# Scores 13 steps behind the maxima, attention's constants made in earlier stages, and blocks that end without a GpSimd drain

**Trace summary.** How to read it: one execution, slowest core, us unless ns; L and a number is a source line. 1 busy time by engine, 2 the same in 40 slices (tenths; PEclk the granted TensorE clock), 3 DMA queues, 4 the chain that set the end, 5 groups by cost and what they waited for, 6 DMA issues and landing times. The chain is left out here.

```text
span 1514.7 us, 32921 instructions
## 1 busy us (share of the span) xinstructions
PE 1195.3 (79%) x8239; PEld 616.6 (41%) x8240; DVE 1128.1 (74%) x3361; ACT 895.9 (59%) x2005; POOL 651.8 (43%) x766
## 2 busy tenths in 40 slices
PE   4145279992189899999989989989998988719997
PEld 4135279991022223233233323323322322219997
DVE  6898356654478998898898889889889886236664
ACT  4256245550004777777777777777777777705564
POOL 3227735551243145355435535635543522144554
PEclk8655589995557999999999999999999999959999
DMA  7022423320321332232233124233223310023332
GB/s 237 0 85 94 129 82 102 102 87 25 69 48 41 53 74 52 61 64 71 52 64 86 51 55 88 54 69 64 74 49 64 71 36 23 7 71 98 102 103 66
DMA packets 92186, 107.03 MB, mean 71 GB/s; under 512 B 12523, under 2 KB 77348, under 8 KB 92068
## 3 DMA queue, kind: packets, MB, share of 16 engines
q1 hardware_dynamic: 80064, 78.27, 22.9%
q0 software_dynamic: 10752, 26.30, 5.1%
q10 hardware_dynamic: 1252, 1.08, 0.3%
HBM read 61.74 MB, written 43.07 MB: 69 GB/s over the span
## 5 line engine op out<-in xcount | busy, mean ns | idle before, releaser
L1105 DVE TENSOR_REDUCE neg<-p_max 128x1 f32<-128x512 f32 x1024 | 677.8, 680 | 118.8 <-PE p_max L1341 118.2
L1248 ACT ACTIVATE prob<-p_s 128x512 f32<-128x512 f32 x1024 | 562.8, 599 | 241.4 <-PE p_s L1313 234.1
L1341 PE MATMUL p_max<-k_t,q_t 48*128 48x512 bf16 x1024 | 336.9, 398 | 68.1 <-DVE neg L1105 35.8
L1313 PE MATMUL p_s<-q_t,k_t 64*128 64x512 bf16 x1024 | 334.4, 385 | 29.1 <-ACT prob L1248 27.3
L1327 PE MATMUL p_o<-prob,val 128*32 128x512 f32 x2048 | 273.8, 606 | 10.5 <-ACT o_t L1254 9.5
L782 ACT ACTIVATE hid<-p_hid,pack 128x128 f32<-128x128 f32 x576 | 164.2, 368 | 177.8 <-PE p_hid L742 177.8
L1341 PEld LDWEIGHTS p_max<-k_t,q_t 48*128 48x128 bf16 x1024 | 72.2, 94 | 393.3 <-DVE neg L1105 336.7
L751 PE MATMUL p_res<-w_sb,hid 128*128 x1152 | 155.1, 278 | 1.3 <-DVE res L709 1.1
L742 PE MATMUL p_hid<-xn_t,w_blk 128*128 128x128 f32 x1152 | 155.3, 279 | 0.0
L697 DVE COPY w_blk<-w_sb 128x512 f32 x144 | 61.5, 427 | 120.9 <-PE p_hid L742 85.0
L742 PEld LDWEIGHTS p_hid<-xn_t,w_blk 128*128 128x128 f32 x1152 | 143.2, 195 | 0.2 <-issue 0.2
(11 more groups left out here) (228 smaller groups left out, 1533.2 us busy)
## 6 DMA issues: line engine op xcount, KB each, us to landing
x_blk<-sorted SPq DMA_DIRECT2D x144, 128.5 KB, 2.0
kept<-parts SPq DMA_DIRECT2D x32, 384.0 KB, 2.9
q_t<-kept SPq DMA_DIRECT2D x192, 64.0 KB
k_t<-kept SPq DMA_DIRECT2D x192, 64.0 KB
xb<-x SPq DMA_DIRECT2D x16, 256.0 KB, 3.8
xr<-x SPq DMA_DIRECT2D x16, 256.0 KB, 3.2
q_t<-neg_t SPq DMA_DIRECT2D x192, 4.0 KB
sorted<-pads SPq DMA_DIRECT2D x2, 1028.0 KB, 7.3
```

Source lines behind the costliest of these rows:

```text
L1105: dve.tensor_reduce(neg[:, j, 2 * g + a:2 * g + a + 1], max_bank(n)[:], AX.X, ALU.max, negate=True)\
L1248: act.activation(prob[s % 2][:, k, :], p_s[k % 2][:], ACT.Exp, scale=SCALE)\
L1313: pe.matmul(p_s[k % 2][:], k_t[b % 3][rows, h // 2, t * P:(t + 1) * P], q_t[b % 3][rows, h // 2, :], start=True, stop=True).then_inc(s_don ...
L1341: pe.matmul(max_bank(n)[:], q_t[b % 3][rows, g, j * P:(j + 1) * P], k_t[b % 3][rows, g, :], start=True, stop=True).then_inc(max_done, 1)
```

**Starting point.**

- time, median of 3: 1517.57 us (1516.8 to 1518.55)
- the profiled execution: its own time, its span: 1516.53 us, 1514.7 us
- PE busy in the span: 1195.3 us (79%)
- DVE busy: 1128.1 us (74%)
- ACT busy: 895.9 us (59%)
- POOL busy: 651.8 us (43%)
- attention, from its first instruction to the next block's first load: 350 us to 1360 us of the span
- one row in the middle of attention (684 to 738 us): PE, DVE, ACT busy: 49.4, 47.5, 40.2 us of 54 us

**Computes.**

```python
x = x + mixer(layernorm(x))        # keeps 128 of 512 tokens of a row, each swapped with its mirror token
x = x + experts(layernorm(x))      # the best of 8 experts for each token: 128 -> 512 -> 128
# attention: B, L, D = 16, 512, 128; 16 heads of 8 features
qkv = jnp.einsum('bld,ed->ble', layernorm(x), w_qkv)
q, k, v = jnp.split(qkv, 3, axis=-1)                       # each reshaped to (B, L, 16, 8)
q, k = _rope(q), _rope(k)
scores = jnp.einsum('blhd,bmhd->bhlm', q, k) * scale
attn = jax.nn.softmax(scores, axis=-1)
out = jnp.einsum('bhlm,bmhd->blhd', attn, v).reshape(B, L, D)
x = x + jnp.einsum('bld,ed->ble', out, w_out)
x = x + experts(layernorm(x))
```

**Change tried.** Three things are done. The first: scores, exponentials and values of a row run three steps earlier against the maxima (`AHEAD = 3`), so that the scores of row b + 1 begin at step 13 of row b; the copies and turns of the maxima and of the outputs move by a step or so to go with it. The second: the weights, rotation tables, val, q_t and k_t are kept in memory of their own and made in routing (weights and tables, by TensorE, ScalarE and GpSimd) and in the first experts (val, q_t and k_t, by GpSimd between its sends), and the spread of k of row 0 is issued by ScalarE instead of SyncE. The third: the blocks are opened with `no_gpsimd_drain=True`. The diff, cut to its core (among what is left out: the same block option in the other blocks, and where the tiles and semaphores are declared):

```diff
...
@@ -519,6 +529,15 @@
                             pe.wait_ge(place_step, PLACE * r + 5)
                             count_tokens(pe, CH, p_rank[:], p_total[:], hit[:], before[:], ones_b[:]).then_inc(rank_done, 1)
 
+                        pe.wait_ge(w_in, 48)
+                        for a in range(4):
+                            last = pe.transpose(p_w[:, a * P:(a + 1) * P], wraw[:, a, :], ident[:])
+                        last.then_inc(w_done, 1)
+                        pe.wait_ge(wide_ready, 2)
+                        for n in range(2):
+                            for j in range(TPB):
+                                last = pe.transpose(p_wide[n][:, j * P:(j + 1) * P], wide[:, n, j, :], ident[:])
+                            last.then_inc(turn_done, 1)
                         chunk(0)
                         with pe.Fori(1, CHUNKS) as r:
                             chunk(r)
@@ -548,6 +567,21 @@
                                 normalise(r, k, lambda one, j: tiles[:, one, 0:D], 1).then_inc(xn_ready, 1)
                             by_feature(r, 1)
 
+                        act.dma_start(rot[:], rope.rearrange("(j p) c -> p j c", p=P)).then_inc(w_in, 16)
+                        act.dma_start(wraw[:, 0:3, :], w_qkv.rearrange("(a e) d -> e a d", e=P)).then_inc(w_in, 16)
+                        act.dma_start(wraw[:, 3, :], w_out).then_inc(w_in, 16)
+                        act.wait_ge(w_done, 1)
+                        act.activation(wt[:], p_w[:], ACT.Copy).then_inc(w_ready, 1)
+                        lo, hi = slice(0, DH // 2), slice(DH // 2, DH)
+                        for k in range(2):
+                            plain, swapped = (wp[:, k, n, :].rearrange("p (a g d) -> p a g d", a=2, d=DH) for n in range(2))
+                            w = p_w[:, k * D:(k + 1) * D].rearrange("p (g a d) -> p a g d", a=2, d=DH)
+                            act.activation(plain, w, ACT.Copy)
+                            act.activation(swapped[:, :, :, lo], w[:, :, :, hi], ACT.Copy)
+                            act.activation(swapped[:, :, :, hi], w[:, :, :, lo], ACT.Copy).then_inc(wp_ready, 1)
+                        for n in range(2):
+                            act.wait_ge(turn_done, n + 1)
+                            act.activation(turn_t[n][:], p_wide[n][:], ACT.Copy).then_inc(turn_ready, 1)
                         chunk(0)
                         with act.Fori(1, CHUNKS) as r:
                             chunk(r)
...
@@ -639,6 +678,22 @@
                                                     tiles[:, i, :], None).then_inc(sent, 16)
                         pool.wait_ge(sent, 16 * NT)
                         pool.sem_inc(passed, 1)
+
+        def clear(pool, i):
+
+            if i < 0:
+                for k in range(3):
+                    pool.memset(val[k][:], 0.0).then_inc(val_set, 1)
+                hold(pool, val_set, 3, passed)
+                for k in range(3):
+                    by_head = val[k][:, 0:TPB * H * NV].rearrange("p (j h d) -> p j h d", j=TPB, d=NV)
+                    pool.memset(by_head[:, :, :, DH:DH + 1], 1.0).then_inc(val_set, 1)
+            if i < 5:
+                k = (i + 1) // 2
+                if i % 2:
+                    pool.memset(q_t[k][:], 0.0).then_inc(rows_set, 1)
+                else:
+                    pool.memset(k_t[k][:].bitcast(F32), TWO_ONES).then_inc(rows_set, 1)
 
         def experts(n, rows, dst):
 
...
@@ -790,7 +845,14 @@
                             hold(pool, res_ready, i + 1, passed)
                             pool.indirect_dma_start(dst, bass.IndirectOffsetOnAxis(ids[:, k % RING:k % RING + 1], 0),
                                                     res[:, k % RING, :], None).then_inc(out_sent[k % RING], 16)
-                        over_blocks(pool, 0, send, 0)
+                        if n == 0:
+                            clear(pool, -1)
+
+                        def send_and_clear(i, k):
+                            send(i, k)
+                            if n == 0 and isinstance(i, int) and i < RING:
+                                clear(pool, i)
+                        over_blocks(pool, 0 if n else RING, send_and_clear, 0)
                         for k in range(RING):
                             pool.wait_ge(out_sent[k], 16 * (NBLK // RING))
                         pool.sem_inc(passed, 1)
...
@@ -902,6 +952,11 @@
                 inv_ready = sem("inv_ready")
                 onT_done, onT_ready, y_done, y_ready = sem("onT_done"), sem("onT_ready"), sem("y_done"), sem("y_ready")
 
+                def score_step(b, s):
+
+                    at = STEPS * b + s + AHEAD
+                    return at // STEPS, at % STEPS, 0 <= at < STEPS * B
+
                 def over_rows(e, first, body):
 
                     for b in range(first, B + 3):
...
@@ -925,35 +979,26 @@
                 def by_head(values):
                     return values[:, 0:TPB * H * NV].rearrange("p (j h d) -> p j h d", j=TPB, d=NV)
 
-                def clear(e, n):
-
-                    e.memset(q_t[n][:], 0.0).then_inc(rows_set, 1)
-                    e.memset(k_t[n][:], 1.0).then_inc(rows_set, 1)
-
-                with nc.Block() as block:
+                def spread(queue, b, k):
+
+                    hold(queue, parts_ready[k], b + 1, passed)
+                    hold(queue, s_done, GH * STEPS * (b - 2), passed)
+                    to = (q_t, k_t)[k][b % 3]
+                    order = ((0, 0, 0, 1, 1, 2), (0, 1, 2, 0, 1, 0))[k]
+                    hold(queue, rows_in[k], 192 * (b - 1), passed)
+                    queue.dma_start(kept[b % 2][k], parts[k][:]).then_inc(parts_out[k], 16)
+                    hold(queue, parts_out[k], 16 * (b + 1), passed)
+                    kept_rows = kept[b % 2][k].rearrange("(a g d) s t -> a s d g t", a=2, d=DH)
+                    for a in range(2):
+                        for n in range(6):
+                            at = a * SLOT + n * DH
+                            queue.dma_start(to[at:at + DH, :, :], kept_rows[a, order[n]]).then_inc(rows_in[k], 16)
+
+                with nc.Block(no_gpsimd_drain=True) as block:
 
                     @block.sync
                     def _(sp):
-                        sp.dma_start(wraw[:, 0:3, :], w_qkv.rearrange("(a e) d -> e a d", e=P)).then_inc(w_in, 16)
-                        sp.dma_start(wraw[:, 3, :], w_out).then_inc(w_in, 16)
-                        sp.dma_start(rot[:], rope.rearrange("(j p) c -> p j c", p=P)).then_inc(w_in, 16)
                         srcv = src[0:T, :].rearrange("(t p) d -> p t d", p=P)
-
...
                         def maxima(b, part):
 
@@ -973,8 +1018,9 @@
                                 hold(sp, hn_ready, b + 2, passed)
                                 sp.dma_start(xb[1 - par][:], srcv[:, TPB * (b + 3):TPB * (b + 4), :]).then_inc(xb_in[1 - par], 16)
                             if valid(c + 2):
-                                spread(b + 2, 0)
-                                spread(b + 2, 1)
+                                spread(sp, b + 2, 0)
+                                if b + 2:
+                                    spread(sp, b + 2, 1)
                             if valid(c + 1):
                                 maxima(b + 1, 0)
 
...
@@ -1066,17 +1101,6 @@
                         dve.tensor_copy(taken[:], region_e[:]).then_inc(taken_set, 1)
                         dve.memset(st[:], 0.0).then_inc(taken_set, 1)
                         dve.wait_ge(taken_set, 2)
-                        dve.wait_ge(w_done, 1)
-                        dve.tensor_copy(wt[:], p_a[:]).then_inc(w_ready, 1)
-                        dve.wait_ge(w_ready, 1)
-                        lo, hi = slice(0, DH // 2), slice(DH // 2, DH)
-                        for k in range(2):
-                            plain, swapped = (wp[:, k, n, :].rearrange("p (a g d) -> p a g d", a=2, d=DH) for n in range(2))
-                            w = wt[:, k * D:(k + 1) * D].rearrange("p (g a d) -> p a g d", a=2, d=DH)
-                            dve.tensor_copy(plain, w)
-                            dve.tensor_copy(swapped[:, :, :, lo], w[:, :, :, hi])
-                            dve.tensor_copy(swapped[:, :, :, hi], w[:, :, :, lo]).then_inc(wp_ready, 1)
-                        clear(dve, 0)
 
                         def statistics(row, to, source, i):
 
@@ -1172,18 +1196,16 @@
                                     if j == 0:
                                         if s == STEPS - 1 and c + 2 == 0:
                                             rotate_and_split(dve, Order(dve, rot_step0), 0, 1)
-                                            clear(dve, 1)
-                                            clear(dve, 2)
-                                        if s == 2 and valid(c):
+                                        if s == 3 and valid(c):
                                             split_out(b, 1)
-                                        if s == 12 and valid(c + 1):
```

(102 more changed lines are left out.)

**Outcome.** Slower: a run takes 4.4% more time than it did.

The changed kernel took 1582.96 us (median of 6, 1577.6 to 1587.84) beside 1516.3 us of the kernel before (1514.87 to 1518.55): ratio 1.044, with a 95% interval of 1.0417 to 1.0463. It is slower by 4.4%, some 66 us. The profiled execution took 1583.69 us, its span was 1580.2 us.

The account below looks back on a forecast made before the run. TensorE and VectorE were taken to run in lockstep in attention, so a late TensorE operand stops both. The sum was 1517.6 + 80 - 14 - 7 - 5, about 1571 us; predicted 1568 us, range 1520 to 1592.

Parts of the forecast that it names:

- The same term: Step 13 of a row: TensorE waits for neg_t issued behind k_t, 6 us mean, 1 back; 15 rows cost 75 us.
- the second half of the maxima: Negated maxima asked for at step 5 of a row: TensorE may wait 5 us for them in all.
- The drains: Block ends: missing drains save 5 us, an estimate from the idle 9.5 us between blocks.
- The constants made beforehand: Before attention's first maximum: q_t, k_t and weights gone save 8 us, two memset sets and SyncE's serial issue 6 us.
- The end of attention: Last row, without maxima: three fewer steps of 3.0 us save 9 us, less 2 for heavier steps at the start.
- The way to the other side: Attention rows: k_t transfers come earlier than read, neg_t lands in time, only gains remain, about 1492 us; faster given 0.15.
- the shift with its waits and shorter end: Attention: scores three steps earlier cost 80 us of waits on TensorE, less 7 us gained at the last row.

**Why the kernel became slower, and where the prediction was right and wrong.**

**The main cause.** With the scores 13 steps behind the maxima, TensorE stands at step 13 of each of the first 15 rows for the negated maxima, since SyncE issues them only after the twelve transfers that read k_t back: 15 waits of 2.1 to 7.5 us, 73.0 us, and 74.4 us with two short ones later. SyncE begins with the maxima 1.5 us after they are ready, needs 3.7 us for its six transfers, and they land 3.9 us behind the last issue, as means. With the six issued first that last part is 1.2 us, so the small transfers were held up by the data of k_t as much as by its issue. VectorE and ScalarE run dry behind TensorE. In the last row no reads of k_t stand ahead, and the same wait is 0.7 us. With the score distance alone put back to 16 steps the kernel took 1501.9 us in place of 1583.0; with the 13 steps kept and the six transfers of the maxima issued ahead of those of k_t it took 1508.1 us. So it is the order on SyncE's queue together with the shift, not the shift by itself.

**The same term, foretold.** The prediction read from the trace of before that the negated maxima (neg_t) would land about 7 us late in a middle row and 6 us as a mean, gave 1 us of that back, and put 75 us on 15 rows. These waits are 4.9 us as a mean and 73.0 us together. That a copy of neg_t one step earlier would not help because SyncE is still at k_t held in a middle row, where neg_t is ready at 796.95 us and SyncE is busy with k_t until 799.6 us. In six other rows SyncE came to neg_t within 0.1 to 0.7 us, and there it was the landing behind k_t's data that kept neg_t late. For the second half of the maxima 5 us were set down; its one wait is 0.65 us.

**The clock was left out.** After 13 of the 15 waits TensorE's granted clock is 0.50 (1.2 GHz), where it was 1.00 (2.4 GHz) before them, for about 6 us in the middle row at 804.55 us; the first wait found it at 0.50 already, and the shortest, 2.07 us, left it at 1.00. The same matmuls are busy 824.3 us from the first maximum to the last score, 11.6 us longer than with the scores put back and 24.1 us longer than with the 13 steps kept and the maxima issued first. In elapsed time, from the first maximum to the last, what is not waiting is 8 us against the one kernel and some 28 us against the other, so the runs do not settle the price of the clock. The Trainium skill, page "TensorE: Matmul & The Clock Gate", section "HAM oscillation — how this bites in real kernels", describes bursts of matmuls that start at the lower clock behind each wait for a transfer; the trace agrees for these 13, with 1.00 before and 0.50 behind the wait.

**The moved small steps were left out.** To make room for the shift, turns, copies and sums were put a step earlier or later, nine lines in all. The prediction gave them no cost. With the scores put back but these left in their new places a row took 55.4 us, with both put back 54.0 us: 21 us in all, 1501.9 against 1480.7 us. The waits of TensorE's maxima for VectorE show that the changed kernel pays it too: 50.1 us in it and with the scores alone put back, 36.4 us with both put back.

**The drains were undersized five times.** The prediction set 5 us for all block ends. The kernel before with the drains alone left out took 1491.9 us, 26.5 us less. Of the 9.5 us that VectorE idles between the first experts and attention, on which the figure rested, 6.0 us were the drain, as it idles 3.5 us there without it. There are four block ends behind sends of GpSimd, the last being that of the program, and they are 5.2, 6.0, 5.9 and 5.9 us shorter; the prediction had priced about one of them.

**The constants made beforehand, half right.** 8 us for the emptier start of attention and 6 us for the k_t of the first row, 14 us, were set against a measured net of 11 us (1491.9 us with the drains alone left out, 1480.7 us with the constants as well). The first gain was undersized: from the last matmul of the first experts to the first transpose of a normalised row of attention it is 24.3 us with the drains alone left out and 13.1 us with the constants made beforehand as well, 11 us less. The second came out at anything from 1 to 8 us: from there to the first maximum it is 45.9 us with the drains alone left out, 38.0 us in the run of 1480.7 us, and 40.4 to 45.2 us in the other kernels that have the constants, 45.2 us in the changed kernel. Why it varies is open. What was missing is a price: the first experts, from first load to last matmul, take 153.1 us in place of 145.8, 7 us longer, as GpSimd sets q_t and k_t while VectorE copies weights. In the changed kernel the three together bring the first maximum 4 us forward, from 402.9 us with the drains alone left out to 398.9. Timeline of VectorE and of GpSimd in the changed kernel:

```profile
202.07 3.96 DVE L752 COPY w_blk<-w_sb 128x512 f32 x1
...
202.22 3.52 POOL L694 MEMSET q_t<- 128x4096 bf16 x1
```

That copy takes 0.43 us elsewhere, and six of them take 1.4 to 4.0 us, each beside one of these memsets; the 7 us are lost within the first 30 us of the stage, while the memsets run. The Trainium skill, "Trainium Architecture — The Big Picture", section "What this means for kernel authors", says that VectorE and GpSimd share a pair of ports to SBUF under an exclusive lock; the trace agrees: the copy ends 0.3 us behind the 3.5 us memset, and not a little later than usual.

**The end of attention** was to gain 9 us less 2: from the last maximum to the last score it is 39.1 us in place of 48.3, 9.2 us less.

**The sum.** Term by term, foretold and measured: the shift with its waits and shorter end 73 us lost, measured 81; the small steps 0, measured 21 lost; the constants 14 us gained, measured 11; the drains 5 us gained, measured 26.5. The measured terms are differences between kernels that follow one another, so that they add up to the result by construction and are no check of it. The prediction's own sum was 1571 us and its forecast 1568; measured were 1583 us. The moved small steps, which were missed (21 us), a shift that cost 8 us more and constants that brought 3 us less stand against drains that brought 21 us more than foreseen. That the total came near is in part luck, these errors cancelling; the term that decided the direction was read rightly.

**The way to the other side** was that neg_t lands in time because the k_t transfers come earlier in a row than read. They do not. With the order on SyncE changed neg_t is nearly in time, 0.7 us late, but then the kernel takes 1508.1 us and not the 1492 us named: reads of k_t issued 3.7 us later reach the first maximum of a row late, 16.5 us in all, and TensorE's maxima wait for VectorE 48.5 us, nearly as long as in the changed kernel, which is the sign of the moved small steps. The best run of the study, 1480.7 us, has the drains and the constants and leaves the scores where they were.

**What to carry to other kernels.**

Before a consumer is moved ahead, read in the trace when its operand is issued on its queue and when it lands, not when it is computed: here the operand was ready in time, but its six small transfers were issued behind twelve large ones and landed 3.9 us after their last issue, in place of 1.2 us when they went first. Price a wait on TensorE with the lower clock that follows it, and setting memory on GpSimd with the VectorE copies that it stops. When a change has several parts, run each alone: here two of three were worth 38 us, and the third, the shift with the small steps moved for it, hid it.

**What the hardware showed that was not expected.**

- A drain of GpSimd at a block's end behind indirect sends cost 5.2 to 6.0 us at each of four ends: at one, 8.6 us from the last send to the next block's first issue, 2.7 us without it.
- Six transfers of 4 KB each land 1.2 to 1.5 us behind their last issue when they go first, and 1.2 to 5.9 us behind it when twelve of 64 KB went before them on the same queue.
- The lower clock can outlast a wait many times over. With scores 14 steps behind, a wait of 1.93 us was followed by a clock of 0.50 for at least 12 us; in that profiled execution TensorE was busy 29 us longer with the same matmuls while its waits were 27.1 us. Not each wait does it: after one of 2.07 us, in the changed kernel, the granted clock stayed at 1.00.
- A GpSimd memset of 3.5 us stretched a VectorE copy from 0.43 to 3.96 us.
